# First attention factor by eight strided 32-row products with one eviction, and two small steps of the norms and the router on GpSimd

## The chip, the core and the metric

One Trainium2 chip, of which one core runs the whole kernel. The metric is the device time in microseconds (us) of one execution. The kernel before took 14434.31 us, the median of three runs (14408.1 to 14438.46).

## What is computed

The input x has 32 samples of 128 channels by 64 by 22 positions, in fp32. For each sample, 1408 tokens of 128 channels:

```python
x = x + conv(gn(x))                       # two Mamba scans (forward, backward) over 64 sequences of 22, fused, layer norm
t = to_tokens(x)
t = t + attn(ln(t))
t = t + ffn(ln(t))
# attn, with 16 heads a:
f = einsum('bih,ha->bia', x, W1[:h]); g = einsum('bjh,ha->bja', x, W1[h:])
s = einsum('bija,a->bij', tanh(f[:, :, None, :] + g[:, None, :, :] + b1), w2[:, 0]) + b2[0]
e = exp(s) * tril(-1);  out = (e / (e.sum(-1) + 1e-10)) @ x
# ffn: router softmax over 8 experts, the two best, renormalised, weighted sum of the experts' products
```

## The kernel before, in words

Everything is built in one function, and a pass of its loop handles one sample: the body of sample n runs its Mamba part and the attention and router of its first tokens, and also what is left of sample n - 1. A barrier of all engines ends each pass. The 1408 tokens are 11 groups of 128, in three tiles of 3, 4 and 4 groups (`BLOCKS`), so most buffers are 128 partitions by up to 512 columns, and the PSUM has eight banks of 512 columns; three of them (`SHARED`) are handed out by the planner.

**Mamba part.** A pass has 96 steps. In a step ScalarE writes two exponentials into PSUM (L824), GpSimd multiplies the rows that came back from DRAM into DBU (L774), VectorE runs two scans (L1151) and one product (`con`, L1161), and TensorE adds the states up (L968). DBU and the exponentials are double, so those of step K + 2 wait for the scans or the product of step K. The rows (`RR`) are stored to DRAM once per unit of 16 steps and loaded back, spread over partitions, by SyncE (L694).

**Attention part.** Each pass has three tiles. For a tile, in this order: TensorE makes the layer's output (`o`, L1041); VectorE takes its statistics (`st1`: one bn_stats and one bn_aggr per group, L1134 and L1138, and the variance constant, L1140); GpSimd raises variance + 1e-5 to the power -1/2 (`rs1`, L805); TensorE transposes the input (`xt`, L1049, L1050); VectorE adds (`yn`, L1224), takes statistics again (`st2`); GpSimd has the power (`rs2`) and the normalised tokens (`xh`, L742); TensorE transposes them (`xht`) and ScalarE copies them to XHT (L904). Two products follow (L1064): `fr` gives the first factor, `gr` the second, both with the weights repeated eight times over the 128 columns, so that row 16 i + a holds head a. Of `fr` only every eighth column is wanted in a row: a token 8 b + i only in rows 16 i + a. VectorE's `fc` therefore multiplies the 512 columns by a mask (L1238), adds up over groups of eight (L1242) and adds the bias b1 (L1243), which leaves `FC`, 128 by 64 columns. ScalarE's tanh (`th`, L882) takes GR as its input and a column of FC as its bias; TensorE's score products (L1016), four of 32 weight columns that write four quarters of the partitions, sum over the heads. ScalarE's exponential, GpSimd's mask of the diagonal tile (L799), the weighted sum (`sum`, L1030) and VectorE's scaling (L1206 to L1208) end a tile.

```python
dve.tensor_tensor(ft, ps[:, bank_of[("fr", i)], 0:L].rearrange("p (b i) -> p b i", i=IB),
                  mask8[:, :].unsqueeze(1).broadcast_to([P, L // IB, IB]), ALU.mult).then_inc(fc_ev, 1)
dve.wait_ge(fc_ev, i + 1)
f = FC[:, a // IB:(a + L) // IB]
link(dve.tensor_reduce(f, ft, AX.X, ALU.add))
dve.tensor_scalar(f, f, b1c[:, 0:1], None, ALU.add).then_inc(fc_ready, 1)
```

**Router part.** Also three times a pass: statistics (`ms`) and power (`rs3`), normalised tokens on GpSimd (`x3n`, L751), transposition, router product (`lg`, L1078: eight columns per group), then on VectorE `lgv`: bias (L1255), maximum over the experts (L1258), and the subtraction of the maximum (L1259); ScalarE's exponential (`lexp`, L921); VectorE compares all pairs (`ge`, L1270), GpSimd ranks them (`rank`, L759 to L762), VectorE makes the gates (L1276 to L1281), and the experts' products (L1092) and their weighted sum (L1106) follow.

**The order.** `plan` lists all jobs of a pass with an engine, a length in us, a due time and the jobs that they follow; `arrange` plays this list through, and its result is the fixed order of every engine's queue, of SyncE's transfers, and of the shared PSUM banks. A queue works strictly in this order, so an instruction that waits holds all those behind it. `link` and `then` are helpers that make VectorE and GpSimd wait for their own last instruction.

Of the kernel before, what the change touches and what calls it, by code (L numbers as in the profile page):

```python
# [9 lines left out]
ALU = mybir.AluOpType  # L10
ACT = mybir.ActivationFunctionType
AX = mybir.AxisListType
# [12 lines left out]
def hybrid_kernel(nc, x, in_wT, conv_wT, conv_b, xproj_w, xprojT, dt_wT, dt_b, Alog, Dp, out_w, fuseT,  # L25
# [29 lines left out]
    with ctx:  # L55
# [3 lines left out]
        def sem(name):  # L59
# [17 lines left out]
        w1r = sb("w1r", [P, 2, IB, HEADS])  # L77
# [56 lines left out]
        FT, XHT, OUT = OB, YN, X3  # L134
# [29 lines left out]
                      "var_t rstd_t xh_ready xht_ps xht_ev fr_ps fc_ev fc_ready gr_ps gr_ev th_att sc_mm exp_done mask_done "  # L164
                      "oo_done t2_done var_x rstd_x x3_ready x3t_ps x3t_ev lg_ps lg_ev lg_ready pexp pg_ready "
# [5 lines left out]
         var_t, rstd_t, xh_ready, xht_ps, xht_ev, fr_ps, fc_ev, fc_ready, gr_ps, gr_ev, th_att, sc_mm, exp_done, mask_done,  # L171
         oo_done, t2_done, var_x, rstd_x, x3_ready, x3t_ps, x3t_ev, lg_ps, lg_ev, lg_ready, pexp, pg_ready,
# [44 lines left out]
        POOL0 = 45  # L217
        with nc.Block() as block:
# [11 lines left out]
            def _(pool):  # L230
                n = 0
                for t, value in ((ident, 0.0), (gavg, 0.25), (mask8, 1.0), (above, 1.0),
                                 (earlier, 1.0), (w2b, 0.0), (zero, 0.0), (mhalf, -0.5), (ones, 1.0), (sel, 0.0), (w_dt, 0.0), 
                                 (CP, 1.0)):
                    pool.memset(t[...], value).then_inc(s_pool0, 1)
                    n += 1
# [43 lines left out]
            def _(dve):  # L280
# [17 lines left out]
                for g in range(2):  # L298
                    did(dve.tensor_copy(w1r[:, g, :, :], w1[:, g, :].unsqueeze(1).broadcast_to([P, IB, HEADS])))
# [97 lines left out]
        def body(n, prev, cur, first=False):  # L397
# [51 lines left out]
            def plan():  # L449
# [81 lines left out]
                for i, b in enumerate(tails):  # L531
# [18 lines left out]
                    add(("fc", i), "dve", 1.4, at + 8 + late, ("fr", i))  # L550
# [40 lines left out]
                for m, b in enumerate(moes):  # L591
# [9 lines left out]
                    add(("lexp", m), "act", 0.2, at + 3.5, ("lgv", m))  # L601
# [22 lines left out]
            def freed(key):  # L624

                what = key[0]
                if what in ("x3", "dt2", "z3"):
                    return {"x3": xc_ready, "dt2": dt_in, "z3": z_ready}[what], H2 * (key[1] - U0) + key[2] + 1
                if what == "cp2":
                    return cp_ready, key[1] - U0 + 1  # L630
                if what == "yn":
                    return t12_ev, tile_n[key[1] + 1]
                if what == "exv":
                    return ex_ev, 2 * (moe_n[key[1]] + key[2]) + key[3] + 1
                if what == "outc":
                    return out_ev, moe_n[key[1]] + key[2] + 1
                if what in ("gn2", "gn3"):
                    return gn_ev, int(what[2]) - 1
                one = {"aexp": exp_done, "scale": t2_done, "oc": o_ev, "xhtc": xht_ev,
                       "fc": fc_ev, "grc": gr_ev, "x3c": x3t_ev, "lgv": lg_ev, "ptc": pt_ev}[what]  # L640
                return one, key[1] + 1

            with nc.Block() as block:
# [72 lines left out]
                def _(pool):  # L716
# [8 lines left out]
                    for key in order["pool"]:  # L725
# [18 lines left out]
                        if what == "x3n":  # L744
# [5 lines left out]
                            for k in range(len(BLOCKS[moes[m]])):  # L750
                                pool.tensor_scalar(X3[:, k * P:(k + 1) * P], T12[:, a + k * P:a + (k + 1) * P], mv[:, 2, k, 0:1],  # L751
                                                   rs[:, 2, k:k + 1], ALU.subtract, ALU.mult).then_inc(x3_ready, 1)
                        if what == "rank":
# [46 lines left out]
                        if what in ("rs1", "rs2", "rs3"):  # L800
# [3 lines left out]
                            pool.wait_ge((var_y, var_t, var_x)[j], i + 1)  # L804
# [132 lines left out]
                def _(pe):  # L937
# [12 lines left out]
                    for key in order["pe"]:  # L950
# [108 lines left out]
                        if what in ("fr", "gr"):  # L1059
# [4 lines left out]
                            pe.matmul(ps[:, A, 0:L], w1r[:, int(what == "fr"), :, :].rearrange("p i a -> p (i a)"), XHT[:, 0:L],  # L1064
                                      start=True, stop=True).then_inc(fr_ps if what == "fr" else gr_ps, 1)
# [52 lines left out]
                def _(dve):  # L1118
# [12 lines left out]
                    def stats(j, nt, src, done):  # L1131
# [4 lines left out]
                        for k in range(nt):  # L1136
                            dve.wait_ge(v_link, first_ + k + 1)
                            count_(dve.bn_aggr(mv[:, j, k, :], st[:, j, k, :]))  # L1138
                        dve.wait_ge(v_link, links[0])
                        dve.tensor_scalar(va[:, j, 0:nt], mv[:, j, 0:nt, 1], 1e-5, None, ALU.add).then_inc(done, 1)  # L1140

                    for key in order["dve"]:
# [88 lines left out]
                        if what == "fc":  # L1231
                            i = key[1]
                            a, L = cols(tails[i])
                            dve.wait_ge(fr_ps, i + 1)
                            if tails[i] < 2 and OLD:
                                dve.wait_ge(th_att, 16 * OLDP)
                            ft = FT[:, 0:L].rearrange("p (b i) -> p b i", i=IB)
                            dve.tensor_tensor(ft, ps[:, bank_of[("fr", i)], 0:L].rearrange("p (b i) -> p b i", i=IB),  # L1238
                                              mask8[:, :].unsqueeze(1).broadcast_to([P, L // IB, IB]), ALU.mult).then_inc(fc_ev, 1)
                            dve.wait_ge(fc_ev, i + 1)  # L1240
                            f = FC[:, a // IB:(a + L) // IB]
                            link(dve.tensor_reduce(f, ft, AX.X, ALU.add))  # L1242
                            dve.tensor_scalar(f, f, b1c[:, 0:1], None, ALU.add).then_inc(fc_ready, 1)  # L1243
# [5 lines left out]
                        if what == "lgv":  # L1249
# [3 lines left out]
                            if m >= 1:  # L1253
# [4 lines left out]
                            link(dve.tensor_reduce(MX[:, 0:nt], LG[:, 0:nt, :], AX.X, ALU.max))  # L1258
                            dve.tensor_tensor(LP[:, 0:nt, :], LG[:, 0:nt, :], MX[:, 0:nt].unsqueeze(2).broadcast_to([P, nt, EXPERTS]),  # L1259
                                              ALU.subtract).then_inc(lg_ready, 1)  # L1260
# [120 lines left out]
```

## Time and profile before

| What | Value |
|---|---|
| Runs, median (lowest to highest) | 14434.31 us (14408.1 to 14438.46) |
| The profiled execution's own time | 14439.59 us |
| Its span, first to last instruction | 14437.4 us |
| Mean granted TensorE clock | 0.911 of full speed |
| DMA, mean over the span | 135 GB/s |

The profiled execution lies 5.3 us above the median, and 2.2 us of it lie outside the span. Busy times don't count waits; PE and its weight load (PEld) overlap. In the rows, DVE is VectorE, ACT ScalarE, POOL GpSimd, PE TensorE and SPq the queue of transfers that SyncE starts; a group gives the line, engine, operation, output<-inputs and their sizes, the count, the busy us and the mean ns of one, then the idle us just before it and the releasers.

### The profile page before, as it was taken

The numbers are of one execution on the slowest core, as the hardware profiler recorded it, in microseconds if no ns is written. First come the engines' busy times: TensorE is split into PE (matmuls) and PEld (weight loads), VectorE is DVE, ScalarE is ACT, GpSimd is POOL, SyncE is SP. The second block draws the span as 40 slices with busy tenths as digits, with TensorE's granted clock in tenths as the row PEclk, the third lists the DMA queues.
The fourth block names the chain that finished last, engine by engine and source line by source line (L and its number), as shares of the span: only waits on it lengthen the run. The fifth ranks groups of instructions, "written<-read, shape, count | busy, mean of one in ns | idle before, by whom it ended". The sixth has DMA issues, their size and how long they took to land. (4 is left out here: it accounts for less than half of the span.)

```text
span 14437.4 us, 193647 instructions
## 1 busy us (share of the span) xinstructions
PE 12080.6 (84%) x60268; PEld 4948.3 (34%) x60268; DVE 12331.1 (85%) x16437; ACT 11467.7 (79%) x21393; POOL 8908.3 (62%) x5847
## 2 busy tenths in 40 slices
PE   5888888888888888888888888888888888888887
PEld 1333333333333333333333333333333333333333
DVE  7888888888888889888888888888888888888884
ACT  4877888778888778787788887788877878778786
POOL 5666666666666666666666666666666666666663
PEclk7999999999999999999999899999999999999998
DMA  4444444444444444444444444444444444444442
GB/s 135 141 135 138 137 135 140 137 133 138 137 138 138 131 137 138 139 139 137 135 137 138 139 137 133 136 138 139 139 135 134 138 133 140 135 133 138 135 136 67
DMA packets 1102765, 1947.30 MB, mean 135 GB/s; under 512 B 79156, under 2 KB 1080813, under 8 KB 1101679
## 3 DMA queue, kind: packets, MB, share of 16 engines
q1 hardware_dynamic: 1101678, 1933.98, 46.1%
q8 instruction: 540, 8.85, 0.3%
q14 instruction: 547, 4.47, 0.1%
HBM read 1713.50 MB, written 220.21 MB: 134 GB/s over the span
## 5 line engine op out<-in xcount | busy, mean ns | idle before, releaser
L774 POOL TENSOR_TENSOR DBU<-RR,BR 128x924 f32<-128x924 f32 (+1 forms) x3072 | 6701.3, 2185 | 4278.2 <-DVE ps L1151 3124.3
L1151 DVE TENSOR_TENSOR_SCAN ps<-ps,DBU 128x484 f32<-128x484 f32 (+1 forms) x6144 | 6720.0, 1127 | 821.4 <-ACT ps L824 423.4
L882 ACT ACTIVATE THS<-GR,FC 128x512 f32<-128x512 f32 (+6 forms) x10752 | 5718.8, 598 | 443.3 <-PE ps L1016 379.0
L824 ACT ACTIVATE ps<-RR,aneg 128x484 f32<-128x484 f32 (+1 forms) x6144 | 3786.2, 642 | 1473.3 <-DVE HC L1161 711.7
L1016 PE MATMUL ps<-THS,w2b 128*32 128x512 f32 (+8 forms) x21504 | 2779.9, 529 | 974.6 <-ACT THS L882 798.4
L1161 DVE TENSOR_TENSOR HC<-ps,CR 128x924 f32<-128x924 f32 (+1 forms) x3072 | 3480.2, 1133 | 83.7
L968 PE MATMUL ps<-HC,sel 128*32 128x484 f32 (+1 forms) x12288 | 3168.2, 640 | 228.7 <-DVE HC L1161 228.5
L968 PEld LDWEIGHTS ps<-HC,sel 128*32 128x32 f32 x12288 | 736.4, 120 | 2322.9 <-issue 1696.1
L980 PE MATMUL ps<-XP,w_conv 128*128 128x462 f32 (+1 forms) x3088 | 1359.5, 583 | 50.0 <-PEq L1323 31.2
L1016 PEld LDWEIGHTS ps<-THS,w2b 128*32 128x32 f32 x21504 | 591.4, 112 | 2181.0 <-ACT THS L882 1329.9
L980 PEld LDWEIGHTS ps<-XP,w_conv 128*128 128x128 f32 x3088 | 566.7, 193 | 786.5 <-issue 699.1
L1092 PE MATMUL ps<-ew,X3T 128*128 128x512 f32 x1408 | 794.6, 651 | 48.9 <-ACT PT L928 29.1
L841 ACT ACTIVATE TH<-ps 128x462 f32<-128x462 f32 (+1 forms) x772 | 421.5, 546 | 378.9 <-PE ps L981 284.0
L1106 PE MATMUL ps<-ident,PR 128*128 128x128 f32 x5632 | 686.4, 275 | 0.0
L1106 PEld LDWEIGHTS ps<-ident,PR 128*128 128x128 f32 x5632 | 657.2, 192 | 0.0
L1030 PE MATMUL ps<-XH,EX 128*128 128x129 f32 x4224 | 589.9, 291 | 75.5 <-POOL EX L799 73.6
L799 POOL TENSOR_TENSOR EX<-EX,above 128x128 f32<-128x128 f32 x352 | 160.7, 457 | 791.8 <-ACT EX L890 790.0
L1030 PEld LDWEIGHTS ps<-XH,EX 128*128 128x128 f32 x4224 | 522.3, 198 | 262.2 <-issue 172.8
L1041 PE MATMUL ps<-w_fo,G 128*128 128x128 f32 x2816 | 411.8, 315 | 182.1 <-issue 174.5
L890 ACT ACTIVATE EX<-ps,b2c 128x512 f32<-128x512 f32 (+3 forms) x672 | 390.7, 581 | 179.2 <-PE ps L1016 178.0
L1290 DVE TENSOR_TENSOR PR<-ps,LP 128x512 f32<-128x512 f32 x704 | 474.2, 677 | 68.2 <-PE ps L1092 57.1
L962 PE MATMUL ps<-XC,diag 128*128 128x462 f32 (+1 forms) x768 | 476.6, 707 | 57.9 <-DVE G L1173 57.6
(131 smaller groups left out, 11048.2 us busy)
## 6 DMA issues: line engine op xcount, KB each, us to landing
RR<-hand SPq DMA_DIRECT2D x4096, 231.0 KB
RR<-hand SPq DMA_DIRECT2D x2056, 242.0 KB
BR<-hand_bc SPq DMA_DIRECT2D x256, 231.0 KB
CR<-hand_bc SPq DMA_DIRECT2D x256, 231.0 KB
hand<-DT SPq DMA_DIRECT2D x128, 462.0 KB, 6.9
hand<-SP SPq DMA_DIRECT2D x128, 462.0 KB, 7.8
BR<-hand_bc SPq DMA_DIRECT2D x130, 242.0 KB
CR<-hand_bc SPq DMA_DIRECT2D x130, 242.0 KB
```

The costliest lines, as they stand in the source:

```text
L774: pool.tensor_tensor(DBU[:, K % 2, :, 0:w], RR[:, K // 2 % 2, 1, g % 2, 0:w].unsqueeze(1).broadcast_to([P, NSH, w]), BR[:, u % 2, :, 0:w], ...
L824: act.activation(ps[:, DA_BANK + K % 2 * NSH + j, 0:w], RR[:, K // 2 % 2, 0, g % 2, 0:w], ACT.Exp, scale=aneg[:, d, HALF * hb + 2 * t + pa ...
L882: act.activation(THS[:, t % RING, 0:width(p, q)], GR[:, start_of(p, q):edges(p)[1]], ACT.Tanh, bias=FC[:, 16 * kt + 4 * q + r:16 * kt + 4 ...
L962: pe.matmul(ps[:, Y_BANK, 0:w], diag[:, d, h, :], XC[:, u % 2, h, 0:w], start=True, stop=False, skip_group_check=True)
L968: last = pe.matmul(ps[32 * t:32 * t + 32, Y_BANK, 0:w], sel[:, par, :], HC[:, (2 * b + i) % NHC, j, 0:w], start=False, stop=(2 * r + i) % ...
L980: pe.matmul(o, w_conv[:, d, t, h * P:(h + 1) * P], taken(d, c, t), start=(t == 0), stop=False)
L1016: pe.matmul(ps[32 * q:32 * q + 32, S, at:at + L], w2b[:, r, :], THS[:, (t + q) % RING, 0:L], start=(r == 0), stop=(r == 3), skip_group_che ...
L1030: last = pe.matmul(ps[:, A, 0:P + 1], EX[:, at:at + P], XH[:, kt, :], start=(kt == 0), stop=(kt == it))
L1092: pe.matmul(ps[:, A, 0:4 * P], X3T[:, k * P:(k + 1) * P], ew[:, 4 * e:4 * e + 4, :].rearrange("p e n -> p (e n)"), start=True, stop=True). ...
L1106: pe.matmul(o, PR[:, e, :], ident[:, :], start=False, stop=False)
L1151: dve.tensor_tensor_scan(a, a, DBU[:, K % 2, j, 0:w], 0.0, ALU.mult, ALU.add).then_inc(scan_done, 1)
L1161: dve.tensor_tensor(HC[:, K % NHC, :, 0:w], ps[:, DA_BANK + K % 2 * NSH:DA_BANK + K % 2 * NSH + NSH, 0:w], CR[:, u % 2, :, 0:w], ALU.mult) ...
```

## The change

The first factor is made by eight products per tile instead of one. The weights `w1f` have the 16 heads in columns 0 to 15 for `par` = 0 and in 16 to 31 for `par` = 1, the others zero. The product (`par`, `q`) reads every eighth column of XHT, from 2 q + `par` on, and writes 32 partitions from 32 q on; the two of a `q` add up in PSUM. What lands there is 128 by 64 columns, already the wanted ones, so `fc` is one instruction that adds the bias while it reads PSUM. The variance constant is added on GpSimd ahead of the power, and the instruction on VectorE and the wait ahead of it are gone; each bn_aggr reports by itself. The subtraction of the logits' maximum is a new job `lsub` on GpSimd. The planner has 0.3 us for `fc` instead of 1.4 us, and `fc_ready` now frees the bank.

```diff
-        w1r = sb("w1r", [P, 2, IB, HEADS])
+        w1r = sb("w1r", [P, IB, HEADS])
+        w1f = sb("w1f", [P, 2, 2 * HEADS])
...
-        FT, XHT, OUT = OB, YN, X3
+        XHT, OUT = YN, X3
...
-                for g in range(2):
-                    did(dve.tensor_copy(w1r[:, g, :, :], w1[:, g, :].unsqueeze(1).broadcast_to([P, IB, HEADS])))
+                did(dve.tensor_copy(w1r[:, :, :], w1[:, 0, :].unsqueeze(1).broadcast_to([P, IB, HEADS])))
+                for par in range(2):
+                    did(dve.tensor_copy(w1f[:, par, HEADS * par:HEADS * (par + 1)], w1[:, 1, :]))
...
-                    add(("fc", i), "dve", 1.4, at + 8 + late, ("fr", i))
+                    add(("fc", i), "dve", 0.3, at + 8 + late, ("fr", i))
...
-                    add(("lexp", m), "act", 0.2, at + 3.5, ("lgv", m))
+                    add(("lsub", m), "pool", 0.2, at + 3.1, ("lgv", m))
+                    add(("lexp", m), "act", 0.2, at + 3.5, ("lsub", m))
...
-                       "fc": fc_ev, "grc": gr_ev, "x3c": x3t_ev, "lgv": lg_ev, "ptc": pt_ev}[what]
+                       "fc": fc_ready, "grc": gr_ev, "x3c": x3t_ev, "lgv": lg_ev, "ptc": pt_ev}[what]
...
+                        if what == "lsub":
+                            m = key[1]
+                            nt = len(BLOCKS[moes[m]])
+                            pool.wait_ge(max_done, m + 1)
+                            pool.tensor_tensor(LP[:, 0:nt, :], LG[:, 0:nt, :], MX[:, 0:nt].unsqueeze(2).broadcast_to([P, nt, EXPERTS]),
+                                               ALU.subtract).then_inc(lg_ready, 1)
...
-                            pool.wait_ge((var_y, var_t, var_x)[j], i + 1)
+                            pool.wait_ge((var_y, var_t, var_x)[j], (moe_n if j == 2 else tile_n)[i + 1])
+                            then(pool.tensor_scalar(va[:, j, 0:nt], mv[:, j, 0:nt, 1], 1e-5, None, ALU.add))
                             pool.tensor_tensor(rs[:, j, 0:nt], va[:, j, 0:nt], mhalf[:, 0:nt],
                                                ALU.pow).then_inc((rstd_y, rstd_t, rstd_x)[j], 1)
...
-                            pe.matmul(ps[:, A, 0:L], w1r[:, int(what == "fr"), :, :].rearrange("p i a -> p (i a)"), XHT[:, 0:L],
-                                      start=True, stop=True).then_inc(fr_ps if what == "fr" else gr_ps, 1)
+                            if what == "gr":
+                                pe.matmul(ps[:, A, 0:L], w1r[:, :, :].rearrange("p i a -> p (i a)"), XHT[:, 0:L],
+                                          start=True, stop=True).then_inc(gr_ps, 1)
+                            else:
+                                of = XHT[:, 0:L].rearrange("p (b i) -> p i b", i=IB)
+                                for par in range(2):
+                                    for q in range(4):
+                                        last = pe.matmul(ps[32 * q:32 * q + 32, A, 0:L // IB], w1f[:, par, :], of[:, 2 * q + par, :],
+                                                         start=(par == 0), stop=(par == 1), skip_group_check=True)
+                                        if par == 1:
+                                            last.then_inc(fr_ps, 1)
...
-                            count_(dve.bn_aggr(mv[:, j, k, :], st[:, j, k, :]))
-                        dve.wait_ge(v_link, links[0])
-                        dve.tensor_scalar(va[:, j, 0:nt], mv[:, j, 0:nt, 1], 1e-5, None, ALU.add).then_inc(done, 1)
+                            dve.bn_aggr(mv[:, j, k, :], st[:, j, k, :]).then_inc(done, 1)
...
-                            dve.wait_ge(fr_ps, i + 1)
+                            dve.wait_ge(fr_ps, 4 * (i + 1))
...
-                            ft = FT[:, 0:L].rearrange("p (b i) -> p b i", i=IB)
-                            dve.tensor_tensor(ft, ps[:, bank_of[("fr", i)], 0:L].rearrange("p (b i) -> p b i", i=IB),
-                                              mask8[:, :].unsqueeze(1).broadcast_to([P, L // IB, IB]), ALU.mult).then_inc(fc_ev, 1)
-                            dve.wait_ge(fc_ev, i + 1)
-                            f = FC[:, a // IB:(a + L) // IB]
-                            link(dve.tensor_reduce(f, ft, AX.X, ALU.add))
-                            dve.tensor_scalar(f, f, b1c[:, 0:1], None, ALU.add).then_inc(fc_ready, 1)
+                            dve.tensor_scalar(FC[:, a // IB:(a + L) // IB], ps[:, bank_of[("fr", i)], 0:L // IB], b1c[:, 0:1], None,
+                                              ALU.add).then_inc(fc_ready, 1)
...
-                            link(dve.tensor_reduce(MX[:, 0:nt], LG[:, 0:nt, :], AX.X, ALU.max))
-                            dve.tensor_tensor(LP[:, 0:nt, :], LG[:, 0:nt, :], MX[:, 0:nt].unsqueeze(2).broadcast_to([P, nt, EXPERTS]),
-                                              ALU.subtract).then_inc(lg_ready, 1)
+                            dve.tensor_reduce(MX[:, 0:nt], LG[:, 0:nt, :], AX.X, ALU.max).then_inc(max_done, 1)
```

Left out are the semaphores' names, the memset of w1f in the setup and the count of its steps.

## Rows read from the trace of the kernel before

**Rows 1.** The page, part 1: busy time, share of the span and instructions of each engine.

```profile
PE 12080.6 (84%) x60268; PEld 4948.3 (34%) x60268; DVE 12331.1 (85%) x16437; ACT 11467.7 (79%) x21393; POOL 8908.3 (62%) x5847
```

**Rows 2.** Timeline of SyncE: input load that opens a pass; start, duration, both in us.

```profile
6694.16 0.36 SPq L650 DMA_DIRECT2D XL<-in_x  x1
...
8024.43 0.36 SPq L650 DMA_DIRECT2D XL<-in_x  x1
```

**Rows 3.** Windows of one pass: length, busy us (instructions) of each engine, PE's clock, DMA.

```profile
core 0: us, PE busy (x) PEld busy (x) DVE busy (x) ACT busy (x) POOL busy (x), PEclk, DMA share, GB/s
...
6724.00:6870.00 146.00, 124.55 (x617) 45.50 (x614) 135.87 (x158) 132.44 (x234) 94.30 (x56) 0.95 0.50 144
...
6893.00:7113.00 220.00, 191.40 (x1003) 83.03 (x1003) 203.45 (x273) 174.09 (x340) 147.56 (x100) 0.94 0.47 136
7113.00:7133.80 20.80, 11.99 (x83) 5.08 (x83) 9.07 (x14) 15.06 (x30) 1.34 (x4) 0.83 0.38 108
sum 439.60, PE 372.48 PEld 153.06 DVE 385.92 ACT 357.78 POOL 278.02; mean PE 74.50 PEld 30.61 DVE 77.18 ACT 71.56 POOL 55.60
```

**Rows 4.** The chain of waits: who waited for whom, us in total, times, longest.

```profile
DVE ps L1151 <- ACT ps L824: 423.4, 264, 5.4
DVE ps L1151 <- POOL DBU L774: 396.6, 164, 33.5
DVE rc L1206 <- PE ps L1030: 378.4, 144, 42.7
DVE T L1224 <- PE ps L1050: 281.4, 95, 6.8
...
DVE OB L1238 <- PE ps L1064: 77.4, 71, 3.6
...
ACT ps L824 <- DVE HC L1161: 711.7, 627, 6.1
```

**Rows 5.** Groups of VectorE: the operations that the change touches; busy, mean ns, idle before.

```profile
L1140 DVE TENSOR_SCALAR va<-mv 128x4 f32<-128x4 f32 (+1 forms) x288 | 108.0, 375 | 9.9
...
L1259 DVE TENSOR_TENSOR LP<-LG,MX 128x32 f32<-128x32 f32 (+1 forms) x96 | 67.9, 707 | 3.3
...
L1243 DVE TENSOR_SCALAR FC<-FC,b1c 128x64 f32<-128x64 f32 (+1 forms) x96 | 64.0, 667 | 3.4
L1238 DVE TENSOR_TENSOR OB<-ps,mask 128x512 f32<-128x512 f32 (+1 forms) x96 | 62.0, 646 | 77.4 <-PE ps L1064 77.4
L1242 DVE TENSOR_REDUCE FC<-OB 128x64 f32<-128x512 f32 (+1 forms) x96 | 61.6, 642 | 3.3
```

**Rows 6.** Timeline of VectorE: a bias addition of that pass and the scan behind it.

```profile
6963.18 1.49 DVE L1243 TENSOR_SCALAR FC<-FC,b1c 128x48 f32<-128x48 f32 x1
6964.58 1.11 DVE L1151 TENSOR_TENSOR_SCAN ps<-ps,DBU 128x462 f32<-128x462 f32 x1
```

**Rows 7.** Groups of VectorE: operations that read PSUM.

```profile
L1206 DVE TENSOR_SCALAR rc<-ps 128x1 f32<-128x1 f32 x352 | 53.7, 153 | 380.6 <-PE ps L1030 378.4
...
L307 DVE TENSOR_SCALAR w_fo<-ps 128x128 f32<-128x128 f32 x4 | 0.9, 278 | 0.0
```

**Rows 8.** Groups of TensorE (first two), and its timeline: a score product with 128 columns.

```profile
L1064 PE MATMUL ps<-YN,w1r 128*128 128x512 f32 (+1 forms) x384 | 221.2, 679 | 54.3 <-ACT YN L904 49.5 <-DVE XC L1182 3.2
...
L1078 PE MATMUL ps<-rw,X3T 128*128 128x8 f32 x704 | 121.4, 298 | 91.7 <-ACT X3T L916 91.4
...
6731.47 0.62 PE L1016 MATMUL ps<-THS,w2b 128*32 128x128 f32 x16
```

**Rows 9.** Groups of GpSimd: the large operation and the small ones.

```profile
L774 POOL TENSOR_TENSOR DBU<-RR,BR 128x924 f32<-128x924 f32 (+1 forms) x3072 | 6701.3, 2185 | 4278.2 <-DVE ps L1151 3124.3 <-DMA RR<-hand 891.2 <-issue 232.0
...
L805 POOL TENSOR_TENSOR rs<-va,mhalf 128x4 f32<-128x4 f32 (+1 forms) x288 | 280.9, 975 | 163.3 <-DVE va L1140 135.0 <-PE ps L1030 20.0
...
L799 POOL TENSOR_TENSOR EX<-EX,above 128x128 f32<-128x128 f32 x352 | 160.7, 457 | 791.8 <-ACT EX L890 790.0
...
L762 POOL TENSOR_TENSOR PR<-PR,behind 128x256 f32<-128x256 f32 (+1 forms) x96 | 56.7, 591 | 7.5
L792 POOL MEMSET DT<- 128x42 f32 (+1 forms) x193 | 36.7, 190 | 11.4
```

More of the change, by code:

```diff
@@ L163, in hybrid_kernel @@
                       "ld_du1 st_bc ld_b0 ld_b1 ld_c0 ld_c1 dt_marked da_ready dbu_done scan_done hc_done y_sum g_done o_ps o_ev ow_ready p_link ge_done rank_done var_y rstd_y xt_ps t12_ev "
-                      "var_t rstd_t xh_ready xht_ps xht_ev fr_ps fc_ev fc_ready gr_ps gr_ev th_att sc_mm exp_done mask_done "
-                      "oo_done t2_done var_x rstd_x x3_ready x3t_ps x3t_ev lg_ps lg_ev lg_ready pexp pg_ready "
+                      "var_t rstd_t xh_ready xht_ps xht_ev fr_ps fc_ready gr_ps gr_ev th_att sc_mm exp_done mask_done "
+                      "oo_done t2_done var_x rstd_x x3_ready x3t_ps x3t_ev lg_ps lg_ev max_done lg_ready pexp pg_ready "
                       "pt_ps pt_ev ex_ps ex_ev out_ps out_ev s_out").split()
@@ L170, in hybrid_kernel @@
          ld_du1, st_bc, ld_b0, ld_b1, ld_c0, ld_c1, dt_marked, da_ready, dbu_done, scan_done, hc_done, y_sum, g_done, o_ps, o_ev, ow_ready, p_link, ge_done, rank_done, var_y, rstd_y, xt_ps, t12_ev,
-         var_t, rstd_t, xh_ready, xht_ps, xht_ev, fr_ps, fc_ev, fc_ready, gr_ps, gr_ev, th_att, sc_mm, exp_done, mask_done,
-         oo_done, t2_done, var_x, rstd_x, x3_ready, x3t_ps, x3t_ev, lg_ps, lg_ev, lg_ready, pexp, pg_ready,
+         var_t, rstd_t, xh_ready, xht_ps, xht_ev, fr_ps, fc_ready, gr_ps, gr_ev, th_att, sc_mm, exp_done, mask_done,
+         oo_done, t2_done, var_x, rstd_x, x3_ready, x3t_ps, x3t_ev, lg_ps, lg_ev, max_done, lg_ready, pexp, pg_ready,
          pt_ps, pt_ev, ex_ps, ex_ev, out_ps, out_ev, s_out) = (sm[name] for name in per_sample)
@@ L215, in hybrid_kernel @@
         late_loads = [(w_dt[0:RANK, :, :], dt_wT.rearrange("d r n -> r d n")), (w_dt[CPN:CPR, :, :], dt_b.unsqueeze(0))]
-        POOL0 = 45
+        POOL0 = 46
         with nc.Block() as block:
@@ L232, in _ @@
                 for t, value in ((ident, 0.0), (gavg, 0.25), (mask8, 1.0), (above, 1.0),
-                                 (earlier, 1.0), (w2b, 0.0), (zero, 0.0), (mhalf, -0.5), (ones, 1.0), (sel, 0.0), (w_dt, 0.0),
+                                 (earlier, 1.0), (w2b, 0.0), (zero, 0.0), (w1f, 0.0), (mhalf, -0.5), (ones, 1.0), (sel, 0.0), (w_dt, 0.0),
                                  (CP, 1.0)):
```

## The prediction

> **What bounds the kernel now.** I read the page's busy times first. The span is 14437.4 us, VectorE (DVE) is busy 85% of it, TensorE (PE) 84%, ScalarE (ACT) 79%, GpSimd (POOL) 62% [rows 1]. No engine is full, so a share alone decides nothing. Two input loads, each the first transfer of a pass of the loop and three passes apart, lie 1330.27 us apart [rows 2], 443.4 us a pass; 32 samples of this length are 14190 us, so nearly all the time is this loop. One pass of it, cut into stretches, comes next [rows 3]. In the two long ones DVE is busy 135.87 of 146.00 us (93%) and 203.45 of 220.00 us (92%); in the first of them ACT is busy 132.44 us (91%) and in the second PE 191.40 us (87%). In its last 20.80 us DVE is busy 9.07: there it waits for others. So DVE is first, with two engines close behind.
>
> Then the waits [rows 4]. DVE stands still for the exponentials of ACT 423.4 us, for DBU of POOL 396.6 us, for the attention sum on PE 378.4 us, for the transposed input on PE 281.4 us and for the first factor's product 77.4 us. In the other direction ACT waits for a DVE product 711.7 us, and POOL for a scan of DVE 3124.3 us [rows 9]. The reader is to see two things: ACT and POOL mostly follow DVE, so a shorter DVE moves them too; but some stops (transposed input, attention sum, and DBU when its rows come late from DRAM, 891.2 us in [rows 9]) have other causes, and time saved just ahead of such a stop is lost in it.
>
> **DVE, what goes.** All are groups of [rows 5]. The masked product is 96 times 646 ns, 62.0 us; the reduction over eight 61.6 us; the bias addition 64.0 us; the variance constant 288 times 375 ns, 108.0 us; the subtraction of the logits' maximum 67.9 us. That is 363.5 us busy. Ahead of the last four stand short waits for the instruction before, 3.3 + 3.4 + 9.9 + 3.3 = 19.9 us. Together 383.4 us. The durations differ much within a group: one bias addition of the pass took 1.49 us [rows 6], the group's mean is 667 ns. I count the means whole, since what is removed took that long.
>
> **DVE, what comes.** One addition of the bias per tile that reads 64 columns of PSUM, 96 times. The nearest rows are the 128x1 reading of PSUM, 153 ns, and the 128x128 one, 278 ns [rows 7]; between them by columns lies 0.153 + 63/127 x 0.125 = 0.215 us, 20.6 us in all. Bounds: 14.7 and 26.7 us. DVE's load falls by 383.4 - 20.6 = 362.8 us, 11.3 us a pass.
>
> **PE.** The product for the first factor is two passes over 512 columns (384 in one tile of three); with the second factor's the group is 221.2 us for 192 products, 1.15 us each [rows 8]. It becomes eight products of 32 weight columns on 64 input columns, 16 passes. The lower bound is the score product of the same shape with twice the columns, whose 16 passes took 0.62 us because the four quarters of the array run together. The upper bound is the router product, 121.4 us for 704 passes of eight columns, 172 ns each: 16 of them take 2.76 us [rows 8]. I take 0.62 us, as that row has the same four quarters in the same order; a gain of 0.53 us per tile, and since DVE waited for this product before 71 of 96 tiles [rows 4], 38 us of it count. Bounds: a gain of 51 us, a loss of 96 x 1.61 = 155 us.
>
> The new products read their input in steps of 32 bytes, which no row here shows. The Trainium skill (Advanced Engine Details and Errata, SBUF Cachelines) says that SBUF has lines of 16 bytes and that an access pattern with a new line at every element is penalised. By the score row the sum has a gain of 38 us here; by that rule it would be smaller or a loss.
>
> **POOL.** It gets 288 small additions and 96 subtractions of 128x32. Small POOL operations here: a 128x4 power 975 ns, a 128x128 product 457 ns, an addition of 256 or 192 elements 591 ns, a memset 190 ns [rows 9]. From 457 at 128 and 591 at 235 elements on average a slope of 1.25 ns gives 0.34 us at 32 elements; the addition of four I put at 0.30 us, between the memset and that, and each needs a link to the power behind it, for which the links ahead of the rank addition stand, 7.5 us for 96 or 0.08 us. Sum 288 x 0.38 + 96 x 0.34 = 142 us, 4.4 us a pass; bounds 288 x 0.19 = 55 us and 288 x 0.975 + 96 x 0.591 = 338 us, at the power's and the rank addition's means. I count it at nothing: POOL is 62% busy, and its DBU wait for a scan 1.0 us on average (3124.3 us for 3072); in the chain to the power the addition takes the place of DVE's 375 ns. If that cover is gone it costs up to 142 us. Queued behind the subtraction's wait for the maximum are the rank products and the next DBU; DVE's scan waits for that one.
>
> **ACT, SP, setup.** The first factor arrives up to 2 us earlier for ACT's tanh. No DMA is added or moved; the order in which SP issues them can change, since it comes from a planner that now has other lengths. One more memset and one more copy in the setup are under 1 us.
>
> **How much passes.** Upstream the sum is 362.8 + 38 = 401 us. In this pass work is removed at 15 places (nine statistics, three factors, three logits), and DVE stands still 54 us in all [rows 3]. The first statistics of each tile stand just ahead of the stop for the transposed input, which came 95 times for 96 tiles [rows 4]: what is saved there is lost there. The factors' places are better: behind one of them DVE goes straight on with a scan [rows 6]. So I weigh by place. The factors have 62.0 + 61.6 + 64.0 + 6.7 - 20.6 = 174 us on DVE and 38 us of PE, 212 us, of which I pass 0.55, as DVE's waits for DBU and ACT are mostly led back to DVE; the logits 71 us at 0.4; the statistics 118 us at 0.13. That is 117 + 28 + 15 = 160 us, a share of 0.4, 5 us a pass. The bounds of the share are 0.1 (every stop absorbs) and 0.9 (DVE alone sets the pace). The profiled execution took 14439.6 us, 2.2 us over its span; minus 160 us that is 14279.6 us. The median of the runs, 14434.3 us, is 5.3 us under that execution: 14274, rounded to **14275 us**, 1.1% less. A measurement of this kernel can tell about 0.2%, 29 us, from no change.
>
> **Rivals.**
> - *DVE alone sets the pace.* 0.9 x 401 = 361 us go: 14073 us. For it: 93% in the long stretches. Against: 54 us of stops a pass. Chance 0.10.
> - *The stops absorb it.* Share 0.1 to 0.2, 40 to 80 us go: about 14375 us. For it: PE and ACT are within a few per cent of DVE. Against: both wait for DVE far more than DVE for them. Chance 0.13, a third of it within 0.2%.
> - *The strided products are slow.* 2.76 us each: the loss of 155 us counts at the tiles' waits, and against 0.4 x 363 = 145 us saved it leaves 14434 + 155 - 145 = 14444 us; with half of the loss 14367 us. For it: no row shows such a read. Against: nothing in this trace. This is what the rule on SBUF lines named above would give. Chance 0.10.
> - *POOL becomes the last (slower).* The place is POOL's queue: the subtraction waits for the maximum, and the DBU behind it starts only then, so that DVE's next scan has to wait a whole DBU, 2.19 us [rows 9], three times a pass; and nine additions with their link hold back a DBU each, 0.38 us. That is 6.6 + 3.4 = 10 us a pass, less the 5 us gained, 5 us x 32 = 160 us more: 14595 us; with half of it as many as gained, no change, 14434 us. It decides from the point where the DBU stands under 0.4 us ahead of its scan. For it: DVE already waits 396.6 us for DBU. Against: the 1.0 us that a DBU waits for its scan on average. Chance 0.07.
> - *The order changes for the worse.* The planner reads 0.3 instead of 1.4 us for the factor, frees its PSUM bank earlier, and has a new job; all queues may be reordered. In one and the same order the pass of [rows 3] took 439.6 us against the mean of 443.4 us, so small shifts of time move a pass by 4 us; half of that, kept in every pass, is 64 us. It widens every case by that much, and in 0.05 it overturns the gain.
> - *The change doesn't do what it says.* The eight products put token 8b + 2q + par into rows 32q + 16par, which is the mask's diagonal, so the reduction is indeed not needed. No chance is kept for this.
>
> **How the numbers follow.** The likeliest case has 0.55, with 14275 us and a range of its own of 14170 to 14365 (share 0.2 to 0.6, order 64 us). The range has to go on to the absorbing case and most of the strided one above, and below it half of the DVE case: 14120 to 14430. Outside are half of the DVE case (0.05), most of POOL (0.05), the bad order (0.05) and a part of the strided case (0.03), 0.18 together. Faster by over 0.2% (under 14405): 0.55 + 0.10 + 0.08 of the absorbed + 0.05 of the strided + 0.02 of the POOL case = 0.80. Slower by over 0.2%: order 0.05 + POOL 0.04 + strided 0.02 = 0.11. Within: 0.09, of the absorbed, the strided and the POOL case.
>
> **What would show it.** Right: DVE's busy time falls to 12331.1 - 363.5 + 20.6 = 11988 us, the factor's eviction takes 0.2 us, the 16 passes 0.5 to 0.7 us, and DVE's idle time grows by about 180 us, from 2106 to 2289. The share is wrong if the span falls by over 240 or under 80 us. Wrong in the terms: the eviction over 0.3 us, the group of the eight products over 1.15 us, or the wait of DVE's scan for DBU above 396.6 us by over 100 us. Wrong altogether: DVE's busy time falls as said and the span does not.

## The result and the profile after

The changed kernel takes 14473.98 us (median of 20 runs, 14446.05 to 14526.25) beside 14433.97 us for the kernel before (20 runs). The ratio is 1.0027, with a 95% interval of 1.0018 to 1.0036: slower by 0.3%, where 1.1% faster was forecast, and above the range, which ended at 14430 us.

The page of the changed kernel, busy time by engine (its span is 14477.0 us), against [rows 1]:

```profile
PE 12108.1 (84%) x61612; PEld 4921.7 (34%) x61612; DVE 12148.7 (84%) x15862; ACT 11470.7 (79%) x21393; POOL 8998.9 (62%) x6232
```

VectorE has 182.4 us less to do, about half of the 343 us expected. Its groups, against [rows 5, 6] and the gates' product behind the ranks, which was L1277 before:

```profile
L1168 DVE TENSOR_TENSOR_SCAN ps<-ps,DBU 128x484 f32<-128x484 f32 (+1 forms) x6144 | 6759.7, 1128 | 1207.9 <-ACT ps L834 642.8 <-POOL DBU L783 562.0
...
L1280 DVE TENSOR_TENSOR PR<-LG 128x256 f32<-128x256 f32 (+1 forms) x96 | 100.6, 1048 | 0.0
...
L1287 DVE SCALAR_TENSOR_TENSOR LP<-RK,LP 128x32 f32<-128x32 f32 (+1 forms) x96 | 91.1, 949 | 3.3
...
L1291 DVE TENSOR_TENSOR LP<-LP,MX 128x32 f32<-128x32 f32 (+1 forms) x96 | 62.9, 655 | 3.3
...
L1254 DVE TENSOR_SCALAR FC<-ps,b1c 128x64 f32<-128x64 f32 (+1 forms) x96 | 25.1, 261 | 25.6 <-PE ps L1081 25.6
```

Two things are to be seen. The one addition that is left of the factor (L1254) costs 25.1 us where three operations cost 187.6. And others have become longer without being touched. In the kernel before the same groups were:

```profile
L1151 DVE TENSOR_TENSOR_SCAN ps<-ps,DBU 128x484 f32<-128x484 f32 (+1 forms) x6144 | 6720.0, 1127 | 821.4 <-ACT ps L824 423.4 <-POOL DBU L774 396.6
...
L1270 DVE TENSOR_TENSOR PR<-LG 128x256 f32<-128x256 f32 (+1 forms) x96 | 87.9, 915 | 0.0
...
L1277 DVE SCALAR_TENSOR_TENSOR LP<-RK,LP 128x32 f32<-128x32 f32 (+1 forms) x96 | 53.7, 559 | 3.3
...
L1281 DVE TENSOR_TENSOR LP<-LP,MX 128x32 f32<-128x32 f32 (+1 forms) x96 | 18.1, 189 | 3.3
```

The three products of the gates grew by 12.7 + 37.4 + 44.8 = 94.9 us, and two small operations of the group norm, on 128x1 and not shown here (L1316 and L1317, before L1306 and L1307), by 21.7 + 7.7 = 29.4 us. The single scans didn't grow (1128 against 1127 ns). Their busy time did, by 39.7 us, because two scans that follow each other at once overlap by some 0.1 us in the trace, which counts once, and with more waits between them fewer do. The sum, 164 us, accounts for the missing 161 us. At the same time the scans' waits grew, for ACT's exponentials from 423.4 to 642.8 us and for DBU from 396.6 to 562.0 us. The new products of TensorE and the new steps of GpSimd in the changed kernel, against [rows 8, 9]:

```profile
L1081 PE MATMUL ps<-YN,w1f 128*32 128x64 f32 (+1 forms) x1536 | 59.5, 284 | 58.7 <-ACT YN L914 58.7
```

```profile
L815 POOL TENSOR_TENSOR rs<-va,mhalf 128x4 f32<-128x4 f32 (+1 forms) x288 | 284.3, 987 | 24.0
...
L814 POOL TENSOR_SCALAR va<-mv 128x4 f32<-128x4 f32 (+1 forms) x288 | 68.4, 237 | 195.5 <-DVE mv L1157 195.5
...
L760 POOL TENSOR_TENSOR LP<-LG,MX 128x32 f32<-128x32 f32 (+1 forms) x96 | 30.7, 320 | 23.5 <-DVE MX L1270 23.5
```

The eight strided products of a tile, 16 passes, take 59.5 / 96 = 0.62 us, as forecast; GpSimd gets 68.4 + 24.0 + 30.7 = 123 us where 142 were estimated. The prices of the added operations came out near the forecast, and the kernel is slower all the same. What else is different is in no line of the diff that computes: the planner's length of `fc` went from 1.4 to 0.3 us and it has the new job `lsub`, and with that the order of every queue changed.

### The profile page after: what moved, and what is told of

Its sections match the earlier page's. It is cut to its first block and busy times, and to the rows that moved or that the text cites. A ratio compares the mean times of both kernels' runs of the same rounds, so it can differ in the third digit from the quotient of the medians.

```text
span 14477.0 us, 196145 instructions
## 1 busy us (share of the span) xinstructions
PE 12108.1 (84%) x61612; PEld 4921.7 (34%) x61612; DVE 12148.7 (84%) x15862; ACT 11470.7 (79%) x21393; POOL 8998.9 (62%) x6232
## 5 line engine op out<-in xcount | busy, mean ns | idle before, releaser
L1168 DVE TENSOR_TENSOR_SCAN ps<-ps,DBU 128x484 f32<-128x484 f32 (+1 forms) x6144 | 6759.7, 1128 | 1207.9 <-ACT ps L834 642.8
L1026 PE MATMUL ps<-THS,w2b 128*32 128x512 f32 (+8 forms) x21504 | 2858.0, 544 | 1062.0 <-ACT THS L892 1054.9
L978 PE MATMUL ps<-HC,sel 128*32 128x484 f32 (+1 forms) x12288 | 3032.3, 618 | 347.0 <-DVE HC L1178 340.8
L990 PE MATMUL ps<-XP,w_conv 128*128 128x462 f32 (+1 forms) x3088 | 1526.6, 642 | 90.8 <-ACT EX L900 47.7
L978 PEld LDWEIGHTS ps<-HC,sel 128*32 128x32 f32 x12288 | 670.8, 117 | 2324.3 <-issue 1541.0
L990 PEld LDWEIGHTS ps<-XP,w_conv 128*128 128x128 f32 x3088 | 628.3, 215 | 964.0 <-issue 839.0
```

The costliest lines, as they stand in the source:

```text
L978: last = pe.matmul(ps[32 * t:32 * t + 32, Y_BANK, 0:w], sel[:, par, :], HC[:, (2 * b + i) % NHC, j, 0:w], start=False, stop=(2 * r + i) % ...
L990: pe.matmul(o, w_conv[:, d, t, h * P:(h + 1) * P], taken(d, c, t), start=(t == 0), stop=False)
L1026: pe.matmul(ps[32 * q:32 * q + 32, S, at:at + L], w2b[:, r, :], THS[:, (t + q) % RING, 0:L], start=(r == 0), stop=(r == 3), skip_group_che ...
L1168: dve.tensor_tensor_scan(a, a, DBU[:, K % 2, j, 0:w], 0.0, ALU.mult, ALU.add).then_inc(scan_done, 1)
```

## The experiments

All kernels below ran with the kernel before on the same chip. The median of the kernel before lay between 14375 and 14463 us from one group of runs (one chip) to the other, so between groups only ratios are compared, and direct differences only within one.

**Work and order apart.** The first kernel keeps every old instruction and takes the new plan; `lsub` then stands in GpSimd's list and issues nothing.

```diff
-                    add(("fc", i), "dve", 1.4, at + 8 + late, ("fr", i))
+                    add(("fc", i), "dve", 0.3, at + 8 + late, ("fr", i))
-                    add(("lexp", m), "act", 0.2, at + 3.5, ("lgv", m))
+                    add(("lsub", m), "pool", 0.2, at + 3.1, ("lgv", m))
+                    add(("lexp", m), "act", 0.2, at + 3.5, ("lsub", m))
```

> The instructions of the kernel before in the order of queues and banks of the changed kernel (planner with 0.3 us for the factor and the job lsub, which issues nothing). Theory O (the new order costs what the lighter VectorE gains): slower than before by 100 to 250 us, ratio 1.007 to 1.017. Rival W (the new work itself costs, through GpSimd's queue and the shared waits, and the order is neutral): within 0.3% of before.

Measured: 14574.07 us beside 14448.89 us, ratio 1.0100 (1.0087 to 1.0113); by the medians alone it is 1.0087. The second is its counterpart: the changed kernel with the old plan.

```diff
-                    add(("fc", i), "dve", 0.3, at + 8 + late, ("fr", i))
+                    add(("fc", i), "dve", 1.4, at + 8 + late, ("fr", i))
...
-                return arrange(jobs)
+                order, bank_of, before = arrange(jobs)
+                for m in range(len(moes)):
+                    order["pool"].insert(order["pool"].index(("rank", m)), ("lsub", m))
+                return order, bank_of, before
```

> All the new work in the order of queues and banks of the kernel before (planner with 1.4 us and without lsub; lsub put just ahead of rank on GpSimd). Theory O: faster than before by 80 to 220 us, ratio 0.985 to 0.995, VectorE busy some 12100 us. Rival W: 0 to 60 us slower than before, as the changed kernel is (ratio 1.000 to 1.004).

Measured: 14355.65 us, ratio 0.9934 (0.9921 to 0.9946). So the work gains 0.7% and the order loses 1.0%; 0.9934 x 1.0100 = 1.0033, and the changed kernel has 1.0027. The two effects nearly multiply, and theory O, that the order costs what the work gains, holds. With the queues the planner also hands out the shared PSUM banks anew; the two were not taken apart.

**Which entry of the plan.** The kernel before with the one number changed:

```diff
-                    add(("fc", i), "dve", 1.4, at + 8 + late, ("fr", i))
+                    add(("fc", i), "dve", 0.3, at + 8 + late, ("fr", i))
```

> The kernel before with one number changed, the planner's length of the factor, 0.3 for 1.4 us; TensorE's queue is then the one of the changed kernel. If the length makes the bad order: ratio 1.007 to 1.013, as with the new job too (1.010). Rival: the job lsub makes it, then this is within 0.2% of before.

Measured: 14487.59 us beside 14375.33 us, ratio 1.0080 (1.0066 to 1.0093). TensorE's and SyncE's queues are those of the run with the new job too; the job `lsub` has little part in the order. The same number was then changed for one of the three tiles of a pass only (`0.3 if b == 2 else 1.4`, and `b == 0`):

> The kernel before with the planner's length of the factor at 0.3 us for the first of a pass's three tiles alone (1.4 for the others); TensorE's queue has 140 rows of difference from before. If this tile's new length makes the bad order: ratio 1.006 to 1.012. Rival: it is the middle tile's, then this is within 0.3% of before.

> The same with 0.3 us for the middle tile alone (78 rows of difference on TensorE). If the loss of 5 us in steps 72 to 76 comes with this tile's place: ratio 1.006 to 1.012. Rival: within 0.3% of before. If both this and the first tile's are slower, the order of before was a lucky hit and any other costs.

Measured: the first tile alone 14544.35 us beside 14462.80 us, ratio 1.0050 (1.0037 to 1.0063); the middle one alone 14470.57 us, ratio 1.0007 (0.9994 to 1.0021). The first tile's cost is below the 1.006 to 1.012 expected for the bad order and above the rival's 0.3%, so it makes a part of it. The last tile alone was not timed; by the planner's own code it moves 25 of TensorE's 244 jobs of a pass, against 55 for the middle, 101 for the first and 107 for all three. So not every other order costs.

**Other lengths.** Factor and variance in the new form, the subtraction on VectorE, with the length at 1.4 us (the old order), 1.5 us and 0.8 us. A tenth of a microsecond more moves nearly as many of TensorE's jobs as 0.3 does (98 against 107).

> Factor and variance, subtraction left on VectorE, order of before. If the parts add up: ratio 0.987 to 0.991, 130 to 190 us faster, better than either alone. Rival: GpSimd is the next to bind, and the two together give no more than the factor alone, ratio 0.991.

> Factor and variance as in the run without a new length, with the planner's length of the factor at 1.5 for 1.4 us, which reorders the queues about as much as 0.3 us does. If every other order is worse than the one of before because that one was a lucky hit: 0.3 to 1.3% slower than the same work in the order of before. Rival: only the wrong way of a short length is bad, then it equals the same work in the old order within 0.2%.

> Factor and variance with the planner's length at 0.8 us, a third order. If the old order was a lucky hit: 0.5 to 1.3% slower than the same work in the old order, as with 1.5 us (1.1%). Rival: within 0.3% of it.

Measured: in the old order 0.9963 (0.9950 to 0.9976), with 1.5 us on the same chip 1.0073 (1.0058 to 1.0088), 14316.42 against 14476.30 us, 1.1% apart. With 0.8 us, on another chip, 1.0066 (1.0050 to 1.0083) beside 0.9950 (0.9934 to 0.9967) for the same work in the old order: 14548.77 against 14376.62 us, 1.2% apart. How near the length is to the truth is not what counts: the new eviction takes 0.26 us, and still the plan made with 1.4 us serves the new work better than those made with 0.8 and 1.5, and by the first two runs better than the one made with 0.3. In most of these orders TensorE's granted clock was also lower than in the kernel before on the same chip (0.908 against 0.917 with 1.5 us, 0.905 against 0.914 with 0.8, 0.912 against 0.917 with 0.3), and how much of the cost goes through it is open. It doesn't go with the cost throughout: the order that costs nothing had 0.908 against 0.913, and the one of the first tile 0.913 against 0.913.

**The parts of the work, all in the old order.** The factor alone, the variance alone and the subtraction alone:

> Only the first factor's part, in the order of before. Theory O: it carries most of the gain, 60 to 150 us faster (ratio 0.990 to 0.996). Rival A (the stops absorb it): within 30 us of before. Rival W: at most 30 us either way.

> Only the variance constant moved to GpSimd, in the order of before. VectorE loses 288 operations. Theory O with my weights: 0 to 40 us faster. Rival W (GpSimd's added operation and link hold back DBU): 20 to 80 us slower, and the wait of VectorE's scans for DBU grows by that much.

> Only the subtraction of the logits' maximum moved to GpSimd, put just ahead of rank, in the order of before. If the parts add up in one order (all three 0.66% faster, factor 0.89%, variance 0.23%), this part costs 0.3 to 0.6%: ratio 1.003 to 1.006, 40 to 90 us slower, with more waiting for the gates behind ScalarE's exponential. Rival: it is neutral (within 0.15%) alone, and the parts don't add up because the combined kernel meets a stop of its own.

Measured: factor 14319.15 us beside 14448.89, ratio 0.9911 (0.9897 to 0.9925); variance 14415.05 us, 0.9977 (0.9967 to 0.9986); subtraction 14353.98 us beside 14375.33, 0.9990 (0.9981 to 0.9999). My expectation that the subtraction costs 0.3 to 0.6% fell: alone it is a small gain. But the product of the first two is 0.989, and together they gave 0.9963, a smaller gain than the 0.987 to 0.991 expected and than the rival's 0.991. Since that was another chip, the comparison was made again, twice.

> All the new work in the order of before once more, beside the next run on the same chip: if the subtraction on GpSimd costs in company, this is 20 to 60 us slower than the next; if it is neutral, the two agree within 20 us.

> Factor and variance in the order of before once more, for the comparison on one chip: ratio 0.989 to 0.996 (0.9963 on the chip of the last call, which ran before faster; 0.9887 from the parts on the chip of the first).

Measured on one chip: all three parts 14383.44 us, ratio 0.9950 (0.9935 to 0.9964); factor and variance 14389.81 us, 0.9951 (0.9938 to 0.9963). The subtraction neither gains nor costs in company.

> The factor's part alone in the order of before, beside the next two on one chip. If the parts add up: 20 to 40 us slower than both together. If the variance's part takes back some of the gain: 20 to 60 us faster than both together.

> The variance's part alone once more: ratio 0.996 to 0.999 if it gains by itself as in its first run (0.9977); 1.000 or above if that was the chip.

> Both together on the same chip. If the parts add up: the product of the two ratios beside it, 0.987 to 0.990. If not: 0.994 to 0.997, no better than the factor alone.

Measured on one chip, beside 14450.86 us: factor 14359.51 us, 0.9933 (0.9917 to 0.9948); variance 14417.66 us, 0.9974 (0.9961 to 0.9987); both 14376.62 us, 0.9950 (0.9934 to 0.9967). They don't add up: 0.9933 x 0.9974 = 0.9907. Beside the factor the variance's part gives nothing; the 17 us by which the factor alone is faster than both are within the intervals. The first chip says the same of all three: 0.9911 x 0.9977 x 0.9990 = 0.988 by the parts, 0.9934 together. The waits show what it exchanges. VectorE's waits with the variance's part alone (span 14390.4 us):

```profile
DVE ps L1150 <- POOL DBU L774: 637.5, 219, 33.3
...
DVE ps L1150 <- ACT ps L825: 286.6, 241, 6.9
```

and with the factor's part alone (span 14327.1 us):

```profile
DVE ps L1168 <- ACT ps L832: 477.5, 313, 6.6
...
DVE ps L1168 <- POOL DBU L782: 367.8, 142, 32.6
```

Against [rows 4] the variance on GpSimd raises the scans' wait for DBU by 241 us and lowers the one for ACT by 137 us; the factor does neither by much (29 us less, 54 us more). In all runs that have the variance's part in the old order the wait for DBU is above 500 us (516.7 to 637.5), and in both with the factor alone and in the one with the subtraction alone it is below 375 us. That the scans wait longer for GpSimd when it has the variance's part is thus seen; that the added operations hold its queue back, and that this eats the gain, is argued from it.

**Where the order costs.** The stretch from the product of step 72 to that of step 76 of a pass (L1161 on VectorE, mean over the 31 passes of the loop, from the starts in the traces; rows marked with the same letter are of one chip):

```
                                         steps 72 to 76   step 95 from the    period of
                                                          first load          the loop
before                                        17.4 us        428.9 us          443.5 us
factor and variance, old order (chip A)       17.4           426.0             441.4
factor and variance, length 0.8 (chip A)      20.9           429.9             446.3
factor and variance, old order (chip B)       17.4           423.5             439.1
factor and variance, length 1.5 (chip B)      21.2           431.2             445.1
length 0.3 alone, old work (chip B)           22.3           429.6             445.9
length 0.3 for the first tile, old work       27.4           433.4             446.9
length 0.3 for the middle tile, old work      17.7           428.7             443.9
changed kernel                                20.3           428.7             445.0
```

In the kernel before, and in the one with 0.3 alone, the four steps take the same time to a tenth in each of the 31 passes; it is the order that makes these four steps long. One such stretch before, VectorE first, then ACT (ScalarE):

```profile
7472.65 1.12 DVE L1161 TENSOR_TENSOR HC<-ps,CR 128x924 f32<-128x924 f32 x1
7473.69 2.13 DVE L1151 TENSOR_TENSOR_SCAN ps<-ps,DBU 128x462 f32<-128x462 f32 x2
7475.85 1.12 DVE L1161 TENSOR_TENSOR HC<-ps,CR 128x924 f32<-128x924 f32 x1
7476.89 0.67 DVE L1134 BATCH_NORM_STATS2 st<-T 128x6 f32<-128x128 f32 x3
7477.48 0.30 DVE L1138 BATCH_NORM_AGGREGATE mv<-st 128x2 f32<-128x6 f32 x3
7477.81 0.45 DVE L1140 TENSOR_SCALAR va<-mv 128x3 f32<-128x3 f32 x1
7478.18 2.12 DVE L1151 TENSOR_TENSOR_SCAN ps<-ps,DBU 128x462 f32<-128x462 f32 x2
```

```profile
7469.76 0.63 ACT L824 ACTIVATE ps<-RR,aneg 128x462 f32<-128x462 f32 x1
...
7471.95 1.28 ACT L871 ACT_TABLE_LOAD   x1
...
7476.86 0.63 ACT L824 ACTIVATE ps<-RR,aneg 128x462 f32<-128x462 f32 x1
```

and with the length at 0.3 us and the old work, VectorE first, then ACT:

```profile
7532.23 1.12 DVE L1151 TENSOR_TENSOR_SCAN ps<-ps,DBU 128x462 f32<-128x462 f32 x1
7533.26 0.68 DVE L1238 TENSOR_TENSOR OB<-ps,mask 128x512 f32<-128x512 f32 x1
7533.97 0.69 DVE L1242 TENSOR_REDUCE FC<-OB 128x64 f32<-128x512 f32 x1
7534.69 0.93 DVE L1243 TENSOR_SCALAR FC<-FC,b1c 128x64 f32<-128x64 f32 x1
7535.54 1.11 DVE L1161 TENSOR_TENSOR HC<-ps,CR 128x924 f32<-128x924 f32 x1
...
7543.71 0.17 DVE L1140 TENSOR_SCALAR va<-mv 128x3 f32<-128x3 f32 x1
7547.55 1.13 DVE L1151 TENSOR_TENSOR_SCAN ps<-ps,DBU 128x462 f32<-128x462 f32 x1 [3.67 <-ACT ps L824]
```

```profile
7536.68 0.65 ACT L824 ACTIVATE ps<-RR,aneg 128x462 f32<-128x462 f32 x1 [2.14 <-DVE HC L1161]
...
7541.36 0.59 ACT L865 ACTIVATE SP<-SP 128x462 f32<-128x462 f32 x1
7541.97 1.28 ACT L871 ACT_TABLE_LOAD   x1
7543.26 1.07 ACT L871 ACTIVATE SP<-SP 128x462 f32<-128x462 f32 x2
7544.35 1.28 ACT L882 ACT_TABLE_LOAD   x1
7545.65 1.34 ACT L882 ACTIVATE THS<-GR,FC 128x512 f32<-128x512 f32 x2
7546.89 0.63 ACT L824 ACTIVATE ps<-RR,aneg 128x462 f32<-128x462 f32 x1
```

In the new order the factor of the last tile stands between a scan and its product. The product comes late, ACT's exponential waits 2.14 us for it, and behind it ACT has the logarithms of the next unit with their two table loads. The next exponential comes only at 7546.89 us, and VectorE stands still 3.67 us. The old order has the same logarithms and table loads, but 7.1 us from exponential to exponential where the new one has 10.2, because there is no exponential between the two halves of the work that leads to the logarithms and a copy and two tanh more stand before them. In the old order no scan of the stretch shown waits for ACT.

This stop is shown, but that it is what the order costs is not. Of the 4.9 us that length 0.3 alone has more in these steps, 4 are given back by step 95, which is 0.7 us later; what follows it takes 445.9 - 429.6 = 16.3 us in place of 14.6. (The row before is of another chip. On its own chip this kernel's median is 112 us above that of the kernel before, 3.5 us a pass and not the 2.4 of the table.) The order of the middle tile is 4.8 us behind the kernel before at step 72, counted from step 0, and level with it again at step 95: it costs nothing. So a stop of this size inside a pass can be made up in full, and which one is not made up stays open. TensorE's, VectorE's, ScalarE's and GpSimd's queues can't be exchanged one at a time between the two orders, since they then wait for each other in a circle. SyncE's alone, or the first three together, could be; this was not tried, so which queue's change does it is not known.

## Why the prediction was wrong

- **Two steps failed.** The main sum took the order of the queues as unchanged, within 64 us, and it added up shares of gains by place. The result lies 40 us above the kernel before where 160 us below was forecast. Of these 200 us the order accounts for 125 to 145 (medians and ratio) and the smaller gain of the work for 65 to 88.
- **The order.** The step that failed is the rival "the order changes for the worse" and the spread given to it: 2 us a pass, 64 us, and 0.05 for overturning the gain. Its price measured alone is 1.0% (0.8% for the length alone), 125 us by the medians or 4 us a pass, twice the spread, and it is enough to overturn the sign. Of the five other orders that were timed (0.3 us for all tiles, for the first, for the middle one; 0.8; 1.5) four cost 0.5 to 1.2% and one nothing that can be measured, so 0.05 was far too low; how other orders than these five would do is not known. The scatter between passes of one order, from which I took the size, says nothing of it.
- **VectorE's load.** Forecast -343 us of busy time, measured -182 in the changed kernel and -247 in the old order (12084.1 us). The forecast counted the means of the removed operations whole. A part of them was waiting for GpSimd, which passed to operations that stayed (below): in the old order the gates' products grew by 67 us of the 96 missing.
- **The share that passes.** 160 us were forecast. All the work in the old order gave 0.5 to 0.7%, 72 to 95 us; of the 401 us upstream that is at most a share of 0.24, not 0.4. What failed is the adding up. Alone, the factor's part gave 0.7 to 0.9%, 97 to 129 us, against 117 forecast, and the variance's 0.2 to 0.3%, 33 to 38 us, against 15; with the subtraction's 14 that is 149 to 176 us, near the 160 forecast. Together they gave half of it. The prediction has no term for what one part takes from the other.
- **The strided products.** Right: 0.62 us for 16 passes, as the score row said, and VectorE's wait for this product fell from 77.4 to 25.6 us in the changed kernel, where 38 us were forecast. The rival built on the reading in steps of 32 bytes fell. By the rule of the Trainium skill (Advanced Engine Details and Errata, SBUF Cachelines) such a pattern is penalised; the trace shows 0.62 us for 64 strided columns and the same 0.62 us for 128 contiguous ones [rows 8], so a penalty that hides in the smaller count isn't excluded, and none is seen in the sum.
- **The eviction.** 0.215 us forecast, 0.261 measured, within the bounds.
- **GpSimd.** 142 us forecast, 123 measured. Counting them at nothing was wrong: the scans' wait for DBU rose by 165 us in the changed kernel (by 239 us against the old work in the same new order, 323.1 us) and by 241 us with the variance's part alone, over the limit of 100 us that I had set. The price of the rival (10 us a pass) was too high all the same, as the variance's part alone is still a gain of 0.2 to 0.3%.
- **The subtraction.** 28 us forecast; 0.1% alone, 14 us, and nothing in company.

The best ratios are those of the factor's part alone in the order of before: 0.9911 and 0.9933 on two chips, faster than the kernel before and than the changed one. Its lead over factor and variance together (0.9950 on the second of these chips) is within the intervals.

## What to carry to other kernels

Where a planner lays down the order of the queues, changing a length in it is a change of its own: time the new work with the old order, and the new order with the old work, before the two are judged together. A length that is nearer to the truth need not give the better order. Gains that were each measured alone need not add up. And a mean duration that holds waiting for another engine isn't saved whole when the operation goes; count the shortest row of the group as what is sure. Here the five removed operations have shortest rows of 168, 183, 253, 545 and 552 ns, which come to 196 us in place of 363.5; less the 20.6 us forecast for the added one, 175 us, and the load fell by 182 and 247 us.

## What the runs showed of the hardware

An operation of VectorE can last until GpSimd's beside it ends. The gates' product of 128x32 (L1287 in the changed kernel) takes 182 ns at its shortest, 1242 ns in the median and 1658 ns at most; before (L1277) the median was 193 ns. Timeline of the changed kernel, VectorE, then GpSimd:

```profile
6998.36 0.39 DVE L1286 TENSOR_REDUCE RK<-PR 128x32 f32<-128x256 f32 x1
6998.79 1.26 DVE L1287 SCALAR_TENSOR_TENSOR LP<-RK,LP 128x32 f32<-128x32 f32 x1
7000.09 0.19 DVE L1289 TENSOR_REDUCE MX<-LP 128x4 f32<-128x32 f32 x1
```

```profile
6997.85 4.25 POOL L783 TENSOR_TENSOR DBU<-RR,BR 128x924 f32<-128x924 f32 x2
```

The first of the two DBU, 2.15 us, ends at about 7000.0, and L1287 at 7000.05. The reductions beside it, with one input, keep their 0.39 and 0.19 us. The Trainium skill (SBUF — State Buffer, Who interferes with whom) says that a DVE instruction with two SBUF inputs contends with a GpSimd instruction that reads SBUF, and that the later one waits until the other is through; by that rule, the trace agrees, and a small product costs what is left of the DBU that it falls behind. All 96 of L1287 say so: 81 last over 0.3 us, and each of them ends within 0.06 us after a DBU; the 15 others, at 0.18 to 0.19 us, have no DBU beside them that outlasts them.

The operations that the change removes had been such places. In the kernel before, 32 of the 96 bias additions L1243 last over 0.4 us (shortest 253 ns, median 255), and over 0.3 us last 73 of the 288 variance constants L1140 (shortest 168, median 170) and 50 of the 96 subtractions L1259 (shortest 183, median 329); every one of these ends within 0.1 us of the end of an operation of GpSimd. None of the 352 readings of PSUM at L1206 lasts over 0.3 us. Which operation falls behind a DBU is again a matter of the order: the old instructions in the new order already show 22.1 of the 37.4 us by which the group L1287 grew (75.8 against 53.7 us).
